# Metaformer block on one core: every load split into partition halves on two queues, identity and share packed with pixels, twelve early matmuls of zeros instead of nine, and the order of work drawn up anew

## The chip, the cores and the metric

The kernel runs on one core of a Trainium2 chip, in one launch. The metric is device microseconds (us) of that core, as the median of several executions. One further execution was recorded by the profiler; all rows below come from it. Engine names: PE is the matmul engine (PEld its weight loads), DVE the vector engine, ACT the scalar engine, POOL the GpSimd engine, SP the sync engine, which here only issues transfers.

## What is computed

`x` has 8 images of 24 channels and 64x64 pixels, float32. Cut to what matters:

```python
def _ln_c(v, eps=1e-06):                       # layer norm over the 24 channels of a pixel
    ...
    return (v - m) / jnp.sqrt(s + eps)
...
x = x + _L0_conv_ref(_ln_c(x))                 # x * (V / (V + 1e-6)), V: visits of a map of steps
t = _to_tokens(x)
t = t + _L0_ffn_ref(_ln_t(t), W1, b1, W2, b2)  # 24 -> 96 -> relu -> 24, operands in 5/2-bit float, sums in fp16
x = _from_tokens(t, x)
```

For a layer-normed input the channel mean of every pixel is zero but for rounding, so the map V is the same for all images. The kernel takes the factor V/(V+1e-6) as a constant input, called `share`, does the whole computation with it, and checks late (`unevenness`, `flag`) that the mean is indeed flat; a second pass that would be taken otherwise is skipped here.

## The kernel before

The pixels are cut into 8 groups, n = 0 to 7. A group is a tile of 128 partitions x 24 channels x 32 pixels (768 float32 to a partition, 384 KB). The whole input is loaded once and stays in SBUF.

**Loads.** SP issues eight loads, one per group, each over all 128 partitions (L329), and then one of weights and biases, `w1` to `b2`, 771 float32 to a partition (L330). ACT issues two small ones: the identity matrix `ident`, 128x128 float32, 64 KB (L548), and `share`, as large (L552). PE uses `ident` as the stationary operand for all sums over channels.

**Statistics.** A group goes through these steps. The channel sum is taken on DVE for groups 0 and 1 (`reduce_pixels`, L780), on PE for groups 2 and 3 (`sum_channels`, L573, six matmuls a group), and for groups 4 to 7 together by 24 matmuls in four parts (`sum_late_channels`, L583; its first part waits for all of groups 4 to 7). The program lists a float32 matmul once, and the profile lists it as two, so that six matmuls of a group are x12 in the profile. `take_sums` (L789, L791) brings PE's sums over. `centre` (DVE, L800) subtracts the mean, `square` (ACT, L415) squares, `sum_squares` (PE, L601, six matmuls a group) adds the squares up, `take_var` (DVE, L807) takes the result. From there small steps follow on 32 to 128 columns, for a unit of 1, 1, 2 and 4 groups: `first_std` (ACT, L422), `inverse_std` (DVE, L814), `conv_gain` (DVE, L826 to L831, three instructions), `second_std` (ACT, L428), `second_inverse` and `second_norm` (DVE, L843, L848).

**Feed-forward network.** `quantise` (DVE, L857) writes the normed group in 8 bits, `turn` (PE, L619) transposes it, `copy_turned` (ACT, L437) copies that, `first_layer` (PE, L634) runs three tiles, each followed by `round_hidden` (ACT, L446), `bias_relu` (DVE, L869) and `quantise_hidden` (DVE, L878). `second_layer` (PE, L656), `round_ffn` (ACT, L456) and `second_bias` (DVE, L886) end it. The weights are cast by six ACT instructions (`cast_weights`, L468 to L474).

**Sum and store.** `conv` multiplies the centred group by the gain, on POOL for groups 0, 1, 2, 4, 5, 6 (L362) and on DVE for 3 and 7 (L838). Transfers issued by POOL then add the pixels (L350), and for groups 0 to 4 the network's output too (L356); for groups 5 to 7 DVE adds that (`add_ffn`, L897). SP and ACT store (L316, L463).

**What sets the order.** Every engine runs a list of calls written out by hand (`first_groups` of each engine), in that order, and waits on semaphores in it. POOL's `conv` calls have extra waits that only place them in time (L373 to L391). PE runs nine matmuls of zeros (`WARM`, L757) before its first real work, and three more now and then (`keep_busy`, L662).

Of the kernel before, what the change touches and what calls it, by code (L numbers as in the profile page):

```python
# [35 lines left out]
P = 128  # L36
# [22 lines left out]
CB = 4  # L59
# [16 lines left out]
FIXED_AT = {name: sum(list(FIXED.values())[:i]) for i, name in enumerate(FIXED)}  # L76

HIDDEN_BUFS = 4
WARM = 9
# [59 lines left out]
def metaformer_block(nc, x, fixed_in, out):  # L139
    with ExitStack() as ctx:  # L140
# [10 lines left out]
        pixels = sb("pixels", [P, NG, C, GPIX], F32)  # L151
# [4 lines left out]
        fixed = sb("fixed", [P, sum(FIXED.values())], F32)  # L156

        def fixed_part(name):
            return fixed[:, FIXED_AT[name]:FIXED_AT[name] + FIXED[name]]

        ident, flat_share = fixed_part("ident"), fixed_part("share")
        w1_in, b1_in, b2_in = fixed_part("w1")[0:CQ], fixed_part("b1"), fixed_part("b2")
        w2_in = fixed_part("w2")
# [85 lines left out]
        pixels_in = [sem(f"pixels_in{n}") for n in range(NG)]  # L249
        ident_in = sem("ident_in")  # L250
        share_in = sem("share_in")
        weights_in = sem("weights_in")
# [21 lines left out]
        flat_pass, uneven_pass = PassSemaphores(sem, 0), PassSemaphores(sem, 1)  # L274

# [35 lines left out]
        def _(sp):  # L311
# [6 lines left out]
            def first_groups(s):  # L318
                store(s, 0)
                store(s, 1)  # L320
                store(s, 3)
                store(s, 2)
# [20 lines left out]
        def _(pool):  # L343
            def add_pixels(s, n):

                if n in CONV_ON_POOL:
                    pool.wait_ge(s.conv_pool, CONV_ON_POOL.index(n) + 1)
                else:
                    pool.wait_ge(s.conv_vector, CONV_ON_VECTOR.index(n) + 1)
                pool.dma_start(result[:, n], pixels[:, n], accum_op=ALU.add).then_inc(s.residual[n], 16)  # L350
# [21 lines left out]
            def first_groups(s):  # L372
                pool.wait_ge(s.norm2, 2)  # L373
                conv(s, 0)
                add_pixels(s, 0)
                pool.wait_ge(centred_vector, 6)
                conv(s, 1)
                add_pixels(s, 1)
                pool.wait_ge(s.hidden_q, 2)
# [3 lines left out]
                pool.wait_ge(s.ffn_out, 1)  # L383
                conv(s, 4)
                add_ffn_by_dma(s, 0)
                add_pixels(s, 4)
                pool.wait_ge(s.hidden_act, 7)
# [7 lines left out]
                add_pixels(s, 7)  # L395
                add_ffn_by_dma(s, 3)
                add_ffn_by_dma(s, 4)

# [11 lines left out]
        def _(act):  # L410
# [54 lines left out]
            def cast_weights():  # L465

                act.wait_ge(weights_in, 16)
# [20 lines left out]
            def first_groups(s):  # L488
                square(0)
                square(1)  # L490
                first_std(0)
                first_std(1)
                square(2)
                second_std(s, 0)
                second_std(s, 1)
                square(3)
                copy_turned(s, 0)
                cast_weights()
# [3 lines left out]
                first_std(2)  # L502
                square(6)
                round_hidden(s, 0, 1)
                square(7)
                second_std(s, 2)
                copy_turned(s, 1)
                round_hidden(s, 0, 2)
                first_std(3)
                round_hidden(s, 1, 0)  # L510
                round_hidden(s, 1, 1)
                round_ffn(s, 0)
                copy_turned(s, 2)
                round_hidden(s, 1, 2)
# [25 lines left out]
                round_hidden(s, 7, 0)  # L540
                round_hidden(s, 7, 1)
                round_ffn(s, 5)
# [24 lines left out]
        def _(pe):  # L567
            def sum_channels(n):

                i = sum(n >= hi for lo, hi in SUM_SETS)  # L570
                pe.wait_ge(pixels_in[n], 16)
                for c in range(0, C, CB):
                    last = nc.tensor.matmul(ps_channel[i][:, n - SUM_SETS[i][0]], ident, pixels[:, n, c:c + CB, :],  # L573
                                            start=(c == 0), stop=(c == C - CB))
                last.then_inc(sums_ready, 1)

            def sum_late_channels(part):

                if part == 0:
                    for n in range(4, NG):  # L580
                        pe.wait_ge(pixels_in[n], 16)
                for c in range(part * 6, (part + 1) * 6):
                    last = nc.tensor.matmul(ps_late_channels, ident, pixels[:, 4:NG, c, :],  # L583
# [100 lines left out]
            def first_groups(s):  # L684
                sum_channels(2)
                sum_channels(3)
                sum_squares(0)
# [13 lines left out]
                first_layer(s, 0, 1)  # L701
                turn(s, 1)
                sum_squares(4)
                sum_squares(5)
                first_layer(s, 0, 2)
                sum_squares(6)
                sum_squares(7)
                first_layer(s, 1, 0)
                first_layer(s, 1, 1)
                pe.wait_ge(second_weights, 1)  # L710
# [3 lines left out]
                first_layer(s, 1, 2)  # L714
                turn(s, 2)
                first_layer(s, 2, 0)
                first_layer(s, 2, 1)
                turn(s, 3)
                keep_busy(s, 1)
# [25 lines left out]
                keep_busy(s, 5)  # L745
                first_layer(s, 7, 1)
                second_layer(s, 5)
# [12 lines left out]
            pe.wait_ge(ident_in, 16)  # L760
# [7 lines left out]
        def _(dve):  # L768
# [8 lines left out]
            def reduce_pixels(n):  # L777

                dve.wait_ge(pixels_in[n], 16)
                link(nc.vector.tensor_reduce(groups_pixels(channel_sums, range(n, n + 1)),  # L780
                                             pixels[:, n].rearrange("p c s -> p s c"), AX_X, ALU.add))
# [13 lines left out]
            def centre(n):  # L795
# [3 lines left out]
                for lo, hi in channel_steps(n):  # L799
                    nc.vector.scalar_tensor_tensor(centred[:, n, lo:hi, :], group_values(channel_sums, n)[:, lo:hi, :],  # L800
                                                   -1.0 / C, pixels[:, n, lo:hi, :], ALU.mult,
# [14 lines left out]
            def conv_gain(s, u):  # L816

                if s is flat_pass:

                    dve.wait_ge(share_in, 16)  # L820
# [248 lines left out]
            def first_groups(s):  # L1069
# [15 lines left out]
                quantise(s, 0)  # L1085
                second_inverse(s, 1)
                second_norm(s, 1)
# [5 lines left out]
                take_var(2)  # L1093
                centre(7)
                inverse_std(2)
                conv_gain(s, 2)
                bias_relu(s, 0, 0)
                bias_relu(s, 0, 1)
                quantise_hidden(s, 0, 0, 2)
                second_inverse(s, 2)  # L1100
                conv(s, 3)
                bias_relu(s, 0, 2)
                second_norm(s, 2)
                quantise_hidden(s, 0, 2, 3)
                take_var(3)
                quantise(s, 2)
                inverse_std(3)
                bias_relu(s, 1, 0)
                conv_gain(s, 3)
                bias_relu(s, 1, 1)  # L1110
                second_bias(s, 0)
                quantise(s, 3)
                second_inverse(s, 3)
                quantise_hidden(s, 1, 0, 2)
                bias_relu(s, 1, 2)
                second_norm(s, 3)
                quantise_hidden(s, 1, 2, 3)
                bias_relu(s, 2, 0)
# [107 lines left out]
```

## Time and profile before

| quantity | value |
|---|---|
| time, median of 3 runs | 69.67 us (69.44 to 70.43) |
| time of the profiled execution | 69.31 us |
| its span, first to last instruction | 67.4 us |
| PE, DVE, ACT, POOL busy | 77%, 81%, 65%, 35% of the span |
| mean granted PE clock | 0.959 |
| DMA over the span | 12.05 MB, 179 GB/s on average |

How to read it: the time has 1.9 us outside the span. Busy shares are averages over a short front, in which the engines wait for the input, and a long back, in which they wait little. Views by stretch of time and the chain of waits tell these apart. All times of day below are counted from the span's start.

### The profile page before, as it was taken

What the parts mean: (1) busy time and instruction counts of PE and PEld (TensorE: products, weight loads), DVE (VectorE), ACT (ScalarE), POOL (GpSimd) and SP (SyncE); (2) the same over time, 40 slices, a digit from 0 to 9 for tenths busy, and PEclk for the clock granted to TensorE, in tenths of its full rate; (3) what the DMA queues carried; (4) which work ended last, traced back from release to release, by engine and by line L of the source; (5) the groups of instructions that cost most, each with busy time, mean ns of one, the idle gap of its engine ahead of it and who ended that gap; (6) DMA issues with size and microseconds to landing.
All of it is one profiled execution on the core that took longest, in us unless ns stands there. A gap on an engine that the chain in (4) does not pass through costs nothing.

```text
span 67.4 us, 1342 instructions
## 1 busy us (share of the span) xinstructions
PE 51.8 (77%) x468; PEld 38.1 (57%) x472; DVE 54.7 (81%) x113; ACT 43.7 (65%) x67; POOL 23.6 (35%) x25
## 2 busy tenths in 40 slices
PE   2970699999999999999458696988999699844000
PEld 1320699999999899986213562744727263643000
DVE  2049940998959999989999999999999899999900
ACT  2511350038384999708999999999999999435000
POOL 2000000000098950038959989584534350000000
PEclk9999658999999999999999999999999999999985
DMA  0899999100000949100399798999999999894771
GB/s 0 232 336 327 403 418 402 62 0 0 0 10 0 173 71 193 29 0 0 58 180 197 168 210 153 244 274 213 190 322 204 186 224 226 316 398 162 271 270 29
DMA packets 4761, 12.05 MB, mean 179 GB/s; under 512 B 528, under 2 KB 1040, under 8 KB 4752
## 3 DMA queue, kind: packets, MB, share of 16 engines
q0 software_dynamic: 1872, 5.11, 38.3%
q1 hardware_dynamic: 2448, 6.49, 25.6%
q10 hardware_dynamic: 432, 0.33, 1.6%
q8 instruction: 5, 0.08, 0.5%
q14 instruction: 4, 0.03, 0.2%
HBM read 3.67 MB, written 3.15 MB: 101 GB/s over the span
## 4 chain that ended last, share of the span: by engine, by line
PE 41%; ACT 20%; DVE 12%; issue 10%; DMA 8%; DVEq 2%; SPq 1%; ACTq 0%
ACT hidden_rounded L446 13%; PE ps_ffn L601 12%; DMA pixels<-in_x 8%; PE ps_ffn L583 8%; PE ps_ffn L573 7%; PE ps_hidden L634 5%; PE ps_hidden L601 4%; ACT ffn_rounded L456 4%; PE ps_ffn L656 3%; DVE hidden_act L869 3%; ACT packed_t L437 2%; DVE ffn_out L886 2%; DVE hidden_q L878 2%; DVE packed L857 1%; DVEq L279 1%
## 5 line engine op out<-in xcount | busy, mean ns | idle before, releaser
L446 ACT ACTIVATE hidden_rounded<-ps_hidden 128x1024 f16<-128x1024 f32 x24 | 24.2, 1064 | 0.0
L362 POOL TENSOR_TENSOR result<-centred,gain 128x768 f32<-128x768 f32 x6 | 11.0, 1830 | 24.2 <-DVE ps_values L848 17.6
L634 PE MATMUL ps_hidden<-packed_t,w1q 96*128 96x512 fp8e5 x48 | 14.1, 381 | 3.7 <-ACT packed_t L437 2.5
L869 DVE TENSOR_SCALAR hidden_act<-hidden_rounded,b1q 128x1024 f16<-128x1024 f16 x24 | 11.4, 480 | 0.0
L415 ACT ACTIVATE squares<-centred 128x768 f32<-128x768 f32 (+1 forms) x9 | 6.8, 764 | 4.4 <-DVE centred L800 4.4
L656 PEld LDWEIGHTS ps_ffn<-w2q,hidden_q 128*128 128x128 fp8e5 x168 | 7.8, 98 | 2.0 <-issue 0.6
L350 POOL DMA_DIRECT2D result<-pixels x8 | 8.0, 1046 | 2.6 <-POOL result L362 1.5
L878 DVE TENSOR_SCALAR hidden_q<-hidden_act 128x2048 uint16<-128x2048 uint16 (+1 forms) x16 | 8.8, 551 | 0.0
L601 PE MATMUL ps_ffn<-squares,fixed 128*128 128x128 f32 x72 | 8.8, 276 | 0.0
L601 PEld LDWEIGHTS ps_ffn<-squares,fixed 128*128 128x128 f32 x72 | 8.5, 192 | 0.3
L634 PEld LDWEIGHTS ps_hidden<-packed_t,w1q 96*128 96x128 fp8e5 x48 | 3.4, 97 | 8.8 <-ACT packed_t L437 3.6
L656 PE MATMUL ps_ffn<-w2q,hidden_q 128*128 128x96 fp8e5 x168 | 8.3, 206 | 0.1
L800 DVE SCALAR_TENSOR_TENSOR centred<-ps_values,pixels 128x768 f32<-128x768 f32 (+1 forms) x9 | 7.5, 863 | 0.1
L857 DVE TENSOR_TENSOR packed<-centred,ps_values 128x768 fp8e5<-128x768 f32 x8 | 7.4, 945 | 0.1
L573 PE MATMUL ps_ffn<-pixels,fixed 128*128 128x128 f32 x24 | 4.5, 372 | 2.7 <-DMA pixels<-in_x 2.7
L456 ACT ACTIVATE ffn_rounded<-ps_ffn 128x768 f16<-128x768 f32 x7 | 5.9, 848 | 1.0 <-PE ps_ffn L656 1.0
L356 POOL DMA_DIRECT2D result<-ffn_out x5 | 4.7, 939 | 4.4 <-DVE ffn_out L886 4.3
L573 PEld LDWEIGHTS ps_ffn<-pixels,fixed 128*128 128x128 f32 x24 | 4.4, 285 | 3.2 <-issue 3.2
L422 ACT ACTIVATE std<-square_sums,eps_c 128x32 f32<-128x32 f32 (+2 forms) x4 | 1.4, 345 | 6.9 <-DVE square_sums L807 6.9
L437 ACT ACTIVATE packed_t<-ps_turned 96x512 bf16<-96x512 bf16 x8 | 5.0, 621 | 1.3 <-PE ps_turned L619 1.3
L583 PE MATMUL ps_ffn<-pixels,fixed 128*128 128x128 f32 x48 | 5.7, 276 | 0.0
L583 PEld LDWEIGHTS ps_ffn<-pixels,fixed 128*128 128x128 f32 x48 | 5.5, 192 | 0.0
(54 smaller groups left out, 57.0 us busy)
## 6 DMA issues: line engine op xcount, KB each, us to landing
pixels<-in_x SPq DMA_DIRECT2D x8, 384.0 KB, 6.3
result<-pixels POOLq DMA_DIRECT2D x8, 384.0 KB, 5.2
out<-result SPq DMA_DIRECT2D x7, 384.0 KB, 2.9
result<-ffn_out POOLq DMA_DIRECT2D x5, 384.0 KB, 5.0
fixed<-in_fixed SPq DMA_DIRECT2D x1, 385.5 KB, 8.3
out<-result SPq DMA_DIRECT2D x1, 192.0 KB, 2.3
out<-result ACTq DMA_DIRECT2D x1, 192.0 KB, 2.9
fixed<-in_fixed ACTq DMA_DIRECT2D x2, 64.0 KB, 4.2
```

The source lines that it names most:

```text
L350: pool.dma_start(result[:, n], pixels[:, n], accum_op=ALU.add).then_inc(s.residual[n], 16)
L362: nc.gpsimd.tensor_tensor(result[:, n], centred[:, n], group_values(gain, n), ALU.mult).then_inc(s.conv_pool, 1)
L446: nc.scalar.activation(hidden_rounded[:, i % HIDDEN_BUFS], ps_hidden[:, i % 2], ACT.Copy).then_inc(s.hidden_rounded, 1)
L456: nc.scalar.activation(ffn_rounded[:, n % 2].rearrange("p (h j) b m -> p h (j b m)", h=2)[:, lo:hi], ffn_banks(n)[:, lo:hi, 0:JP * CQ], AC ...
L573: last = nc.tensor.matmul(ps_channel[i][:, n - SUM_SETS[i][0]], ident, pixels[:, n, c:c + CB, :], start=(c == 0), stop=(c == C - CB))
L583: last = nc.tensor.matmul(ps_late_channels, ident, pixels[:, 4:NG, c, :], start=(c == 0), stop=(c == C - 1))
L601: last = nc.tensor.matmul(ps_square[u][:, n - UNIT_START[u]], ident, squares[:, n, c * GPIX:(c + CB) * GPIX], start=(c == 0), stop=(c == C ...
L634: last = nc.tensor.matmul(ps_hidden[:, i % 2, b * BANK:(b + 1) * BANK], w1q[:, t * P:(t + 1) * P], packed_t[:, n % 2].bitcast(E5M2)[:, b:: ...
L656: last = nc.tensor.matmul(ffn_banks(n)[:, half, at * CQ:(at + 1) * CQ], hidden_q[:, n % 2, t, col * P:(col + 1) * P].bitcast(E5M2)[:, 0::2 ...
L857: nc.vector.tensor_tensor(packed[:, n % 2].rearrange("p j (c q) b -> p j c b q", q=Q), centred[:, n].rearrange("p c (j b q) -> p j c b q", ...
L869: nc.vector.tensor_scalar(hidden_act[:, n % 2, t], hidden_rounded[:, (n * TILES + t) % HIDDEN_BUFS], b1q[:, t:t + 1], 0.0, ALU.add, ALU.ma ...
L878: nc.vector.tensor_scalar(hidden_q[:, n % 2, lo:hi], hidden_act[:, n % 2, lo:hi].bitcast(U16), 1.0 / 256, None, ALU.mult).then_inc(s.hidde ...
```

## The change

1. The inputs are packed anew into nine loads: group 0 alone; group 1 with `ident` (896 float32 to a partition); group 2 with `share` (896); groups 3 to 7 alone; weights and biases (771). The tile `loaded` takes the place of `pixels` and `fixed`.
2. Each of the nine is issued in two halves, partitions 0 to 63 by SP and 64 to 127 by ACT. ACT issues all nine of its own before its first compute instruction. Every wait for a load is now for 32 instead of 16, and PE's wait for `ident` is the one for load 1.
3. `WARM` is 12 instead of 9.
4. The lists of calls of PE, ACT, DVE and POOL have calls in another order, POOL's placing waits are others, and SP stores group 2 before group 3. No compute instruction is added or removed but the three matmuls of zeros.

```diff
+LOADS = [["x0"], ["x1", "ident"], ["x2", "share"]] + [[f"x{n}"] for n in range(3, NG)] + [["w1", "w2", "b1", "b2"]]
...
-WARM = 9
+WARM = 12
...
+        load_done = [sem(f"load_done{i}") for i in range(len(LOADS))]
+        pixels_in = load_done[0:NG]
+        ident_in, share_in, weights_in = load_done[1], load_done[2], load_done[NG]
...
+        def load_half(eng, i, half):
+
+            rows = slice(half * P // 2, (half + 1) * P // 2)
+            eng.dma_start(loaded[rows, LOAD_AT[i]:LOAD_AT[i] + LOAD_WIDTH[i]], loads_in[i][rows]).then_inc(load_done[i], 16)
...
-            for n in range(NG):
-                sp.dma_start(pixels[:, n], x[n]).then_inc(pixels_in[n], 16)
-            sp.dma_start(fixed[:, FIXED_AT["w1"]:], fixed_in[:, FIXED_AT["w1"]:]).then_inc(weights_in, 16)
+            for i in range(len(LOADS)):
+                load_half(sp, i, 0)
...
             def first_groups(s):
-                pool.wait_ge(s.norm2, 2)
+                pool.wait_ge(s.scaled_var, 1)
                 conv(s, 0)
                 add_pixels(s, 0)
-                pool.wait_ge(centred_vector, 6)
+                pool.wait_ge(s.norm2, 2)
                 conv(s, 1)
                 add_pixels(s, 1)
-                pool.wait_ge(s.hidden_q, 2)
+                pool.wait_ge(s.hidden_act, 4)
                 conv(s, 2)
...
                 add_pixels(s, 6)
                 add_ffn_by_dma(s, 2)
-                add_pixels(s, 7)
                 add_ffn_by_dma(s, 3)
                 add_ffn_by_dma(s, 4)
+                add_pixels(s, 7)
...
-            act.dma_start(fixed[:, 0:FIXED_AT["share"]], fixed_in[:, 0:FIXED_AT["share"]]).then_inc(ident_in, 16)
-
+            for i in range(len(LOADS)):
+                load_half(act, i, 1)
             act.wait_ge(warm_ready, 1)
             nc.scalar.activation(table_warm[:], table_warm[:], ACT.Sqrt)
-            act.dma_start(fixed[:, FIXED_AT["share"]:FIXED_AT["w1"]],
-                          fixed_in[:, FIXED_AT["share"]:FIXED_AT["w1"]]).then_inc(share_in, 16)
-            act.wait_ge(ident_in, 16)
+            act.wait_ge(ident_in, 32)
...
             def first_groups(s):
                 sum_channels(2)
+                sum_squares(0)
                 sum_channels(3)
-                sum_squares(0)
                 sum_squares(1)
                 sum_late_channels(0)
...
                 centre(1)
+                take_var(0)
+                inverse_std(0)
+                conv_gain(s, 0)
                 take_sums(0)
+                second_inverse(s, 0)
+                take_var(1)
                 centre(2)
-                take_var(0)
-                centre(3)
-                inverse_std(0)
-                take_var(1)
-                conv_gain(s, 0)
                 inverse_std(1)
+                second_norm(s, 0)
                 conv_gain(s, 1)
-                second_inverse(s, 0)
-                second_norm(s, 0)
                 quantise(s, 0)
                 second_inverse(s, 1)
+                centre(3)
                 second_norm(s, 1)
                 quantise(s, 1)
                 take_sums(1)
```

What this does to the lists of instructions is shown at three places. The program's own list names a matmul once; the line numbers of the changed kernel are others.

PE from the matmuls of zeros to the sums of groups 4 to 7. In the kernel before, `fixed` is `ident`:

```order
L758 MATMUL ps_ffn<-warm 128x512 x9
L573 MATMUL ps_ffn<-pixels,fixed 128x128 x12
L601 MATMUL ps_hidden<-squares,fixed 128x128 x12
L583 MATMUL ps_ffn<-pixels,fixed 128x128 x18
L619 MATMUL ps_turned<-ident_bf,packed 96x128 x4
```

In the changed kernel, where L586 is `sum_channels`, L614 `sum_squares` and L596 `sum_late_channels`:

```order
L771 MATMUL ps_ffn<-warm 128x512 x12
L586 MATMUL ps_ffn<-loaded 128x128 x6
L614 MATMUL ps_hidden<-squares,loaded 128x128 x6
L586 MATMUL ps_ffn<-loaded 128x128 x6
L614 MATMUL ps_hidden<-squares,loaded 128x128 x6
L596 MATMUL ps_ffn<-loaded 128x128 x18
L632 MATMUL ps_turned<-ident_bf,packed 96x128 x4
```

The sum of group 0's squares now stands between the channel sums of groups 2 and 3; the number of matmuls up to the late sums is the same 24 beside the zeros.

DVE from the channel sum of group 1 on, kernel before:

```order
L780 TENSOR_REDUCE ps_values<-pixels 128x32
L800 SCALAR_TENSOR_TENSOR centred<-ps_values,pixels 128x768
L791 TENSOR_REDUCE ps_values<-ps_ffn 128x64
L800 SCALAR_TENSOR_TENSOR centred<-ps_values,pixels 128x768
L807 TENSOR_REDUCE square_sums<-ps_hidden 128x32
L800 SCALAR_TENSOR_TENSOR centred<-ps_values,pixels 128x768
L814 RECIPROCAL inv_std<-std 128x32
L807 TENSOR_REDUCE square_sums<-ps_hidden 128x32
```

The same place in the changed kernel, where L793 is the channel sum, L813 `centre`, L820 `take_var`, L804 `take_sums`:

```order
L793 TENSOR_REDUCE ps_values<-loaded 128x32
L813 SCALAR_TENSOR_TENSOR centred<-ps_values,loaded 128x768
L820 TENSOR_REDUCE square_sums<-ps_hidden 128x32
L827 RECIPROCAL inv_std<-std 128x32
L839 TENSOR_TENSOR gain<-loaded,inv_std 128x32
L841 SCALAR_TENSOR_TENSOR scaled_once<-gain,square_sums 128x32
L844 SCALAR_TENSOR_TENSOR scaled_var<-gain,scaled_once 128x32
L804 TENSOR_REDUCE ps_values<-ps_ffn 128x64
L856 RECIPROCAL inv_std<-std 128x32
L820 TENSOR_REDUCE square_sums<-ps_hidden 128x32
L813 SCALAR_TENSOR_TENSOR centred<-ps_values,loaded 128x768
```

The variance of group 0 and the small steps after it now stand ahead of the channel sums that PE makes for groups 2 and 3, and the centring of group 3 has moved far back.

ACT from its start, kernel before:

```order
L548 DMA fixed<-in_fixed 128x128
L551 ACT_TABLE_LOAD
L551 ACTIVATE table_warm<-table_warm 128x1
L552 DMA fixed<-in_fixed 128x128
L555 ACTIVATE ident_bf<-fixed 128x128
```

And in the changed kernel:

```order
L290 DMA loaded<-in_load 64x768
L290 DMA loaded<-in_load 64x896 x2
L290 DMA loaded<-in_load 64x768 x5
L290 DMA loaded<-in_load 64x771
L566 ACT_TABLE_LOAD
L566 ACTIVATE table_warm<-table_warm 128x1
L568 ACTIVATE ident_bf<-loaded 128x128
```

Nine issues of transfers now stand ahead of the table load, where one stood.

## Rows read from the trace of the kernel before

**Rows 1.** The page: busy tenths in 40 slices of 1.68 us.

```profile
PE   2970699999999999999458696988999699844000
DVE  2049940998959999989999999999999899999900
PEclk9999658999999999999999999999999999999985
```

**Rows 2.** Waits of DVE and PE: who waited for whom, us, times, longest.

```profile
DVE ps_values L780 <- DMA pixels<-in_x: 3.1, 1, 3.1
DVE ps_values L791 <- PE ps_ffn L573: 2.7, 1, 2.7
DVE ps_values L789 <- PE ps_ffn L583: 0.8, 1, 0.8
...
PE ps_ffn L573 <- DMA pixels<-in_x: 2.7, 1, 2.7
```

**Rows 3.** The chain that ended last, front: start us, us, what.

```profile
7.33 4.53 PE ps_ffn L573 x24
11.86 2.68 PE ps_hidden L601 x24
14.54 4.02 PE ps_ffn L583 x36
```

**Rows 4.** Issues of transfers: line, engine, count, KB each, us to landing.

```profile
pixels<-in_x SPq DMA_DIRECT2D x8, 384.0 KB, 6.3
result<-pixels POOLq DMA_DIRECT2D x8, 384.0 KB, 5.2
...
fixed<-in_fixed SPq DMA_DIRECT2D x1, 385.5 KB, 8.3
```

**Rows 5.** Stretches: length, PE, PEld, DVE, ACT, POOL busy, PEclk, DMA share, GB/s.

```profile
3.00:4.00 1.00, 1.00 (x4) 0.37 (x3) 0.00 (x0) 0.00 (x0) 0.00 (x0) 1.00 1.05 397
4.00:5.00 1.00, 0.64 (x3) 0.10 (x1) 0.68 (x1) 0.31 (x1) 0.00 (x0) 1.00 0.94 304
5.00:6.00 1.00, 0.00 (x0) 0.00 (x0) 0.96 (x2) 0.00 (x0) 0.00 (x0) 1.00 0.98 306
8.00:9.00 1.00, 1.00 (x7) 1.00 (x7) 0.97 (x2) 0.00 (x0) 0.00 (x0) 0.50 1.00 403
```

**Rows 6.** Timeline of the front: start us, us, instruction, idle time before it.

```profile
0.74 3.92 SPq L329 DMA_DIRECT2D pixels<-in_x  x8
1.19 1.28 ACT L551 ACT_TABLE_LOAD   x1 [1.19 <-PEq L1218]
1.23 3.41 PE L758 MATMUL ps_ffn<-warm 128*128 128x512 bf16 x9 [1.23 <-DVE warm L1169]
4.32 1.45 DVE L780 TENSOR_REDUCE ps_values<-pixels 128x32 f32<-128x768 f32 x1 [3.11 <-DMA pixels<-in_x]
...
4.70 0.48 SPq L330 DMA_DIRECT2D fixed<-in_fixed  x1
...
6.46 0.94 ACT L415 ACTIVATE squares<-centred 128x384 f32<-128x384 f32 x2 [1.72 <-DVE centred L800]
...
8.24 0.96 DVE L800 SCALAR_TENSOR_TENSOR centred<-ps_values,pixels 128x768 f32<-128x768 f32 x1
9.23 0.84 ACT L415 ACTIVATE squares<-centred 128x768 f32<-128x768 f32 x1 [1.84 <-DVE centred L800]
```

**Rows 7.** Timeline from the channel sums of groups 2 and 3 on.

```profile
11.90 0.43 DVE L791 TENSOR_REDUCE ps_values<-ps_ffn 128x64 f32<-128x256 f32 x1 [2.70 <-PE ps_ffn L573]
...
18.44 0.95 DVE L857 TENSOR_TENSOR packed<-centred,ps_values 128x768 fp8e5<-128x768 f32 x1
...
20.21 0.30 DVE L789 COPY ps_values<-ps_ffn 128x128 f32<-128x128 f32 x1 [0.82 <-PE ps_ffn L583]
```

**Rows 8.** Long stretches, columns as in rows 5.

```profile
20.20:64.00 43.80, 35.51 (x359) 24.08 (x362) 42.41 (x86) 36.12 (x51) 21.53 (x19) 1.00 0.75 179
...
40.00:50.00 10.00, 8.77 (x87) 4.87 (x86) 10.00 (x21) 10.00 (x14) 5.85 (x7) 1.00 0.99 230
```

**Rows 9.** Groups by line: busy us, mean ns of one.

```profile
L669 PE MATMUL ps_ffn<-warm 128*128 128x512 bf16 x15 | 4.2, 380 | 0.7 <-ACT ffn_rounded L456 0.5
```

**Rows 10.** Timeline of the end.

```profile
54.44 0.85 POOL L356 DMA_DIRECT2D result<-ffn_out  x1 [1.71 <-DVE ffn_out L886]
...
62.97 1.03 DVE L897 TENSOR_TENSOR result<-result,ffn_out 128x384 f32<-128x384 f32 x2
```

More of the change, by code:

```diff
@@ L75, with width @@
 FIXED = {"ident": P, "share": PIX, "w1": Q * HIDDEN, "w2": TILES * CQ, "b1": TILES, "b2": CQ}
-FIXED_AT = {name: sum(list(FIXED.values())[:i]) for i, name in enumerate(FIXED)}
+LOADS = [["x0"], ["x1", "ident"], ["x2", "share"]] + [[f"x{n}"] for n in range(3, NG)] + [["w1", "w2", "b1", "b2"]]
+def width(name):
+    return FIXED[name] if name in FIXED else C * GPIX
+LOAD_WIDTH = [sum(width(name) for name in load) for load in LOADS]
+LOAD_AT = [sum(LOAD_WIDTH[:i]) for i in range(len(LOADS))]
+LOADED = [name for load in LOADS for name in load]
+LOADED_AT = {name: sum(width(other) for other in LOADED[:i]) for i, name in enumerate(LOADED)}
 HIDDEN_BUFS = 4
-WARM = 9
+WARM = 12
 FILL = 3
@@ L148, in sem, with loaded_part @@
             return ctx.enter_context(nc.semaphore(name))
-        pixels = sb("pixels", [P, NG, C, GPIX], F32)
+        loaded = sb("loaded", [P, sum(LOAD_WIDTH)], F32)
+        def loaded_part(name):
+            return loaded[:, LOADED_AT[name]:LOADED_AT[name] + width(name)]
+        pixels = [loaded_part(f"x{n}").rearrange("p (c s) -> p c s", c=C) for n in range(NG)]
+        late_pixels = loaded[:, LOADED_AT["x4"]:LOADED_AT["x4"] + 4 * C * GPIX].rearrange("p (g c s) -> p g c s", g=4, c=C)
         centred = sb("centred", [P, NG, C, GPIX], F32)
@@ L154, in metaformer_block @@
         result = sb("result", [P, NG, C, GPIX], F32)
[L156 to L163, printed above, removed]
+        ident, flat_share = loaded_part("ident"), loaded_part("share")
+        w1_in, b1_in, b2_in = loaded_part("w1")[0:CQ], loaded_part("b1"), loaded_part("b2")
+        w2_in = loaded_part("w2")
         ident_bf = sb("ident_bf", [P, P], BF16)
@@ L491, in first_groups @@
                 first_std(0)
+                second_std(s, 0)
                 first_std(1)
+                cast_weights()
+                second_std(s, 1)
                 square(2)
-                second_std(s, 0)
-                second_std(s, 1)
+                copy_turned(s, 0)
                 square(3)
-                copy_turned(s, 0)
-                cast_weights()
                 square(4)
@@ L570, in sum_channels @@
                 i = sum(n >= hi for lo, hi in SUM_SETS)
-                pe.wait_ge(pixels_in[n], 16)
+                pe.wait_ge(pixels_in[n], 32)
                 for c in range(0, C, CB):
-                    last = nc.tensor.matmul(ps_channel[i][:, n - SUM_SETS[i][0]], ident, pixels[:, n, c:c + CB, :],
+                    last = nc.tensor.matmul(ps_channel[i][:, n - SUM_SETS[i][0]], ident, pixels[n][:, c:c + CB, :],
                                             start=(c == 0), stop=(c == C - CB))
@@ L580, in sum_late_channels @@
                     for n in range(4, NG):
-                        pe.wait_ge(pixels_in[n], 16)
+                        pe.wait_ge(pixels_in[n], 32)
                 for c in range(part * 6, (part + 1) * 6):
-                    last = nc.tensor.matmul(ps_late_channels, ident, pixels[:, 4:NG, c, :],
+                    last = nc.tensor.matmul(ps_late_channels, ident, late_pixels[:, :, c, :],
                                             start=(c == 0), stop=(c == C - 1))
@@ L713, in first_groups @@
                 second_layer(s, 0)
-                first_layer(s, 1, 2)
-                turn(s, 2)
                 first_layer(s, 2, 0)
                 first_layer(s, 2, 1)
+                keep_busy(s, 1)
                 turn(s, 3)
-                keep_busy(s, 1)
                 first_layer(s, 2, 2)
@@ L1153, in first_groups @@
                 quantise_hidden(s, 6, 2, 3)
+                flag()
                 bias_relu(s, 7, 1)
@@ L1157, in first_groups @@
                 bias_relu(s, 7, 2)
-                flag()
                 quantise_hidden(s, 7, 2, 3)
@@ L1213 @@
     fixed["b2"] = np.tile(np.repeat(np.asarray(L0_ffn_b2), Q), (P, 1))
-    arrays = {
-        "in_x": np.ascontiguousarray(xs.reshape(NG, P, C, GPIX)),
-        "in_fixed": np.ascontiguousarray(np.concatenate([fixed[name] for name in FIXED], axis=1)),
-    }
+    parts = {f"x{n}": xs.reshape(NG, P, C * GPIX)[n] for n in range(NG)} | fixed
+    arrays = {f"in_load{i}": np.ascontiguousarray(np.concatenate([parts[name] for name in load], axis=1))
+              for i, load in enumerate(LOADS)}
     nc = bacc.Bacc("TRN2", target_bir_lowering=False, num_devices=1)
```

80 lines of the change are left out of this document (39 added, 41 removed).

## The prediction, made before the changed kernel ran

> **What bounds the kernel now.** I read the page's busy slices first. DVE is at 9 or more tenths in nearly every slice from the eleventh on, and below that in the front; PE's granted clock falls to 5 and 6 tenths in the fifth and sixth slice [rows 1]. The long stretches say the same in numbers: from 20.2 to 64.0 us DVE is busy 42.4 of 43.8 us, and in 40 to 50 ACT is at 10.0 of 10.0 and the DMA engines at 0.99 too [rows 8]. So the back is full, with DVE as its bound, and whatever starts it earlier ends it earlier by nearly as much. The waits then show that DVE's idle time lies in the front: 3.1 us for the pixels of group 0, 2.7 us for PE's channel sums of groups 2 and 3, 0.8 us for those of groups 4 to 7; PE waits 2.7 us for pixels [rows 2].
>
> The chain of waits gives the front in order. PE runs its zeros until 4.64, sits idle until group 2 is in at 7.33, and from there has no gap: sums of groups 2 and 3 in 4.53 us, two groups of squares in 2.68, three parts of the late sums in 4.02 [rows 3, 6]. The first 24 matmuls have the shape of the next 24, and take 1.85 us longer. In 8 to 9 us the granted clock is 0.50, the 1.2 GHz level, after an idle stretch of 2.7 us [rows 5, 6]. DVE takes the late sums at 20.21 [rows 7]. That instruction is my marker: ahead of it PE is the bound, behind it DVE.
>
> **Loads.** The bytes stay: 8 x 384 + 385.5 + 2 x 64 KB = 3.67 MB. In 8 to 9 us they flow at 403 GB/s with the DMA engines at 1.00, so a second queue adds no rate there; in 4 to 6 us only 305 flow at a share of 0.94 to 0.98, while the small loads of ACT's queue mix in [rows 5]. What the packing changes is the order and the number of small rows (512 bytes each before, none now). Group 0 was first and landed by 4.32; it no longer shares the engines with 64 KB of `ident`, and I take 3.95. Group 1 with `ident` is 459 KB, 1.15 us at 400 GB/s: 5.1. Group 2 with `share` the same: 6.25, where group 2 alone came at 7.33. Groups 3 to 7 follow 0.98 us apart, the last at 11.15; weights at 12.1, where they now land at 4.70 + 8.3 = 13.0 [rows 4, 6]. The other bound is that the mix of two queues keeps the whole load at 305 GB/s: then group 2 is in at 7.2, group 7 at 13.7 and the weights at 15.0. I choose near 400, since the slow stretch coincides with the small rows.
>
> **ACT's issues.** SP needs 3.92 us for eight issues, 0.49 each [rows 6]. Nine on ACT take from 0.75 to about 4.9 instead of one ahead of the table load; then 1.28 us of table load and 0.5 us for the two small activations: ACT is free at 6.6. Its squares of group 0 ran at 6.46, so with DVE 0.35 us earlier ACT still runs them at about 6.6 to 7.5. This costs nothing as long as PE wants them only at 7.6 (below). If that cover were gone, the price is the delay itself, up to 0.4 us.
>
> **Three more matmuls of zeros.** The fillers of the same shape cost 4.2 / 15 = 0.28 us each [rows 9], so the zeros end at 4.64 + 0.84 = 5.5, at most at 5.9 with the 0.38 of the first nine. PE's idle stretch before group 2 is then 0.4 to 0.8 us instead of 2.7, and I expect no fall of the granted clock: 1.85 us saved [rows 3, 6].
>
> **PE's front at the full clock.** One group of six written matmuls is 2.68 / 2 = 1.34 us [rows 3]. Channel sums of group 2: 6.25 to 7.6. Squares of group 0: to 8.95. Group 3 (in at 7.2): to 10.3. Squares of group 1 need DVE and ACT: DVE ends its centring at 9.20 - 0.3 = 8.9, ACT squares it by 9.8 [rows 6], so they run 10.3 to 11.65. Late sums then start at 11.65 instead of 14.54, with group 7 landed at 11.15. Four parts and the turn of group 0 take 5.6 us: 17.3.
>
> **DVE's front.** In the kernel before, everything from `take_sums` to the second `quantise` fills 11.90 to 19.39 without a wait, 7.49 us [rows 7]. Of this 0.43 is `take_sums`, four instructions are 0.95 each, and 14 small ones share the other 3.26, 0.23 each. In the new order the variance of group 1 waits for PE's 11.65; behind it stand 8 of the small ones and all four large ones: 11.65 + 1.9 + 3.8 = 17.35. `cast_weights` now stands ahead of `second_std` of group 1 on ACT: weights at 12.1, six casts of 1.4 us, done near 13.9 beside DVE's gains and `quantise`. With weights at 15.0 it would end at 16.4, and hold DVE by about one us. So the late sums are taken at about 17.5 against 20.21: **2.7 us earlier**.
>
> **The back.** The lists of the back hold the same instructions, and DVE's 42.4 us do not change. `keep_busy` on PE behind an earlier `flag` gains nothing: DVE is busy with group 6 meanwhile. POOL's first product moves from 18.5 to near 11, which spreads its transfers; the last addition of pixels, for group 7, moves behind the last addition of network output, issued at 54.44 [rows 10], so at about 52.7 in the new time. It lands 5.2 us later by the median [rows 4], 57.9, and DVE wants it at 62.97 - 2.7 = 60.3: hidden, with 2.4 us to spare. I set all this at zero; up to 0.3 us of DVE's 1.4 us of gaps in the back might close.
>
> **Sum.** Own time 69.31 - 2.7 = 66.6 us. The median of the runs is 0.36 above the profiled execution, so 67.0 in the metric. Bounds of its own case: group 2 and ACT 0.6 later than I take (gain 2.1, 67.6), or the wait for late sums at the earliest plus 0.5 of closed gaps (gain 3.3, 66.4).
>
> **Rivals.** *A. The halves serialize (slower).* If the 64-partition halves of the two queues got in each other's way so that only about half of 403 GB/s flow, group 7 would land at 2 + 3.28 MB / 0.2 = 18.4 us instead of 12, the late sums would start there and not at 14.54, and the end would move by +3.9: 73.5. It turns to a loss once group 7 lands after 14.5, that is below 262 GB/s. For it: 305 GB/s is what the trace shows while both queues are active; against it: DMA share stays near 1 then, and the small rows explain part. Chance 0.10.
>
> The Trainium skill, page "DMA: Bandwidth & Descriptors", section "Rules for kernel authors", says of transfers to disjoint partition halves that one should not bother, since they serialize on the same 16 engines; its page "SBUF — State Buffer", section "Can I just issue two DMAs to hit both halves?", measured only 6% over a single half. Read strictly, that is rival A; read as sharing of engines, it is my case, in which the second queue brings no rate. No row of the kernel before has two large loads on two queues.
>
> *B. Both queues mix at 305 GB/s.* Group 2 at 7.2, late sums wait for group 7 at 13.7, and are taken at 19.3: gain 0.9, 68.8. Chance 0.14.
>
> *C. The clock falls all the same.* Then 4 groups of matmuls lose up to 1.85 us again: gain 0.9 to 1.2, 68.6. For it: only the gap's length differs. Chance 0.08.
>
> *D. The back takes it.* DMA engines at 0.99 in 40 to 50: if the additions by transfer and not DVE set the pace there, or the moved addition of group 7 lands after 60.3, the gain shrinks to nothing or less: 69 to 70. Against it: the chain of waits has no such transfer. Chance 0.10.
>
> **How the numbers follow.** Forecast 0.58. A, B, C and D hold the other 0.42. What this kernel's measurement tells from no change is about 2%, so below 68.3 or above 71.1 us. Faster: the forecast and a third of B, C and D, 0.68. Same: the rest of these, 0.21. Slower: A and a little of D, 0.11. The range for 8 in 10 is 66.0 to 69.2: it takes in B and C, and leaves out A and half of D.
>
> **What would show it.** Right: group 2 in by about 6.3 (start of PE's channel sums), PEclk near 1.0 throughout the front, late sums starting near 11.7, taken near 17.5, ACT's first squares near 6.6, DMA near 400 GB/s from 3 us on. Wrong: loads still flowing after 13 us (A, B); PE at 0.5 once more (C); new waits of DVE for transfers behind 50 us, or for POOL (D). Should the first squares start past 7.5, the nine issues on ACT cost more than I allow.

## The result, and the profile after

| | before | after |
|---|---|---|
| time, median | 70.44 us (10 runs, 69.41 to 71.88) | 71.60 us (10 runs, 70.92 to 73.19) |
| profiled execution | 69.31 us | 71.07 us |
| span | 67.4 us | 69.3 us |

The ratio is 1.024, with a 95% interval of 1.017 to 1.031: the change makes the kernel slower by about 2.4%. The forecast was 67.0 us and a range of 66.0 to 69.2. The kernel before has faster and slower executions (on the chip of e1 to e4, 5 of 20 at 67.7 to 68.3 us and the others at 69.1 to 71.5; on that of e9 to e11, 3 of 11 at 69.1 to 69.8 and the others at 70.5 to 71.5), so each ratio below compares the faster ones of both kernels, while the medians beside it are over all executions.

The page, busy tenths in slices of 1.73 us, shows where [rows 1] changed:

```profile
PE   2993089999999999997777789797999779942000
DVE  2019960179997999997999999999999999999700
...
PEclk9999955999999999999999999999999999999975
DMA  0899999990290390000089699699999959999761
```

The transfers of the front fill eight slices, where they filled six and a tenth of the seventh, and the granted clock still falls, a slice later. The stretches give the rate (length, PE, PEld, DVE, ACT, POOL busy, PEclk, DMA share, GB/s), to be held against [rows 5]:

```profile
3.00:4.00 1.00, 1.00 (x4) 0.36 (x3) 0.00 (x0) 0.00 (x0) 0.00 (x0) 1.00 1.08 278
4.00:5.00 1.00, 1.00 (x3) 0.30 (x2) 0.06 (x1) 0.00 (x0) 0.00 (x0) 1.00 1.03 222
8.00:9.00 1.00, 0.06 (x1) 0.09 (x1) 0.97 (x2) 0.99 (x5) 0.00 (x0) 0.74 1.06 255
9.00:10.00 1.00, 1.00 (x5) 1.00 (x6) 0.84 (x1) 0.41 (x2) 0.00 (x0) 0.50 1.02 264
12.00:13.00 1.00, 1.00 (x12) 1.00 (x11) 0.00 (x0) 0.00 (x0) 0.00 (x0) 1.00 1.03 295
14.00:15.00 1.00, 1.00 (x11) 1.00 (x10) 0.83 (x4) 0.00 (x0) 0.00 (x0) 1.00 1.02 281
```

The load never gets near 403 GB/s. The DMA engines are at a share of 1.02 to 1.08 in these rows: they are as busy as before, and move about two thirds of the bytes. The timeline of the front, with the issues and ACT ([rows 6] before):

```profile
0.74 5.65 SPq L290 DMA_DIRECT2D loaded<-in_load  x9
0.75 5.98 ACTq L290 DMA_DIRECT2D loaded<-in_load  x9
...
6.76 1.28 ACT L566 ACT_TABLE_LOAD   x1 [6.76 <-issue]
...
8.36 0.92 ACT L430 ACTIVATE squares<-centred 128x384 f32<-128x384 f32 x2
...
16.59 0.52 ACT L483 ACTIVATE w1q<-loaded 96x384 fp8e5<-96x384 f32 x1
...
21.62 0.30 DVE L802 COPY ps_values<-ps_ffn 128x128 f32<-128x128 f32 x1 [0.45 <-PE ps_ffn L596]
```

And the chain that ended last (start us, us, what), as in [rows 3]:

```profile
2.22 6.59 DMA loaded<-in_load
8.81 0.14 issue
8.95 2.90 PE ps_ffn L586 x12
11.84 1.43 PE ps_hidden L614 x12
13.27 1.34 PE ps_ffn L586 x12
14.61 1.34 PE ps_hidden L614 x12
15.95 4.02 PE ps_ffn L596 x36
```

There is no gap in PE's work from 8.95 on, so once group 2 is in, no later load holds PE up here. Group 2 is in at 8.81 instead of 7.2. PE had waited 3.07 us for it, and its first 24 matmuls take 2.90 + 1.43 = 4.33 us where 2.68 are possible. The late sums start at 15.95 instead of 14.54 and are taken at 21.62 instead of 20.21: the marker of the prediction moves by +1.41. From the marker to DVE's last sum it is 42.91 us (64.53) against 42.76 (62.97, [rows 7, 10]), and from there to the span's end 0.3 more: 1.41 + 0.15 + 0.3 is the 1.9 us of the spans.

### The profile page after: what moved, and what is told of

Its sections match the earlier page's. It is cut to its first block, busy times and chain, and to the rows that moved or that the text cites. A ratio compares the mean times of both kernels' runs of the same rounds, so it can differ in the third digit from the quotient of the medians.

```text
span 69.3 us, 1355 instructions
## 1 busy us (share of the span) xinstructions
PE 52.9 (76%) x471; PEld 37.8 (55%) x475; DVE 55.0 (79%) x113; ACT 43.8 (63%) x67; POOL 24.4 (35%) x25
## 4 chain that ended last, share of the span: by engine, by line
PE 41%; ACT 18%; DVE 10%; issue 10%; DMA 10%; ACTq 2%; DVEq 2%
ACT hidden_rounded L461 15%; PE ps_ffn L614 12%; DMA loaded<-in_load 10%; PE ps_ffn L596 8%; PE ps_ffn L586 6%; PE ps_hidden L647 6%; PE ps_ffn L669 5%; PE ps_hidden L614 4%; DVE ffn_out L899 3%; DVE hidden_q L891 3%; ACT packed_t L452 2%; DVE hidden_act L882 2%; ACTq L290 2%; DVE result L910 1%; DVEq L295 1%
## 5 line engine op out<-in xcount | busy, mean ns | idle before, releaser
L461 ACT ACTIVATE hidden_rounded<-ps_hidden 128x1024 f16<-128x1024 f32 x24 | 23.6, 1029 | 0.0
L365 POOL DMA_DIRECT2D result<-loaded x8 | 8.4, 1118 | 1.8 <-POOL result L377 1.5
L614 PEld LDWEIGHTS ps_ffn<-squares,loaded 128*128 128x128 f32 x72 | 8.7, 192 | 0.4
L614 PE MATMUL ps_ffn<-squares,loaded 128*128 128x128 f32 x72 | 8.9, 276 | 0.0
L813 DVE SCALAR_TENSOR_TENSOR centred<-ps_values,loaded 128x768 f32<-128x768 f32 (+1 forms) x9 | 7.5, 857 | 0.1
L586 PE MATMUL ps_ffn<-loaded 128*128 128x128 f32 x24 | 4.4, 353 | 3.1 <-DMA loaded<-in_load 3.1
L586 PEld LDWEIGHTS ps_ffn<-loaded 128*128 128x128 f32 x24 | 4.1, 261 | 3.5 <-issue 3.5
L793 DVE TENSOR_REDUCE ps_values<-loaded 128x32 f32<-128x768 f32 x2 | 2.9, 1464 | 3.7 <-DMA loaded<-in_load 3.7
L596 PE MATMUL ps_ffn<-loaded 128*128 128x128 f32 x48 | 5.7, 276 | 0.0
L771 PE MATMUL ps_ffn<-warm 128*128 128x512 bf16 x12 | 4.6, 568 | 1.2 <-DVE warm L1182 1.2
```

The costliest lines, as they stand in the source:

```text
L365: pool.dma_start(result[:, n], pixels[n], accum_op=ALU.add).then_inc(s.residual[n], 16)
L461: nc.scalar.activation(hidden_rounded[:, i % HIDDEN_BUFS], ps_hidden[:, i % 2], ACT.Copy).then_inc(s.hidden_rounded, 1)
L596: last = nc.tensor.matmul(ps_late_channels, ident, late_pixels[:, :, c, :], start=(c == 0), stop=(c == C - 1))
L614: last = nc.tensor.matmul(ps_square[u][:, n - UNIT_START[u]], ident, squares[:, n, c * GPIX:(c + CB) * GPIX], start=(c == 0), stop=(c == C ...
```

## Experiments

Eleven runs. Each is read at two places: the rate of the load in 8 to 9 us, and the marker.

**Whole loads, one queue (e1).** All nine loads over 128 partitions, by SP alone; packing, orders and 12 zeros as in the changed kernel.

```diff
-            eng.dma_start(loaded[rows, LOAD_AT[i]:LOAD_AT[i] + LOAD_WIDTH[i]], loads_in[i][rows]).then_inc(load_done[i], 16)
+            eng.dma_start(loaded[:, LOAD_AT[i]:LOAD_AT[i] + LOAD_WIDTH[i]], loads_in[i]).then_inc(load_done[i], 16)
...
-            for i in range(len(LOADS)):
-                load_half(act, i, 1)
```

> The changed kernel with its nine loads whole (128 partitions) and all on SP; ACT issues no load. Orders of work, packing and 12 matmuls of zeros stay. Theory 'halves on two queues slow the load': packets of 3072 bytes go back from some 0.17 us to 0.12 us, the load back from 250 to 300 GB/s to about 400, group 2 in by about 6.4 us, late sums start near 11.8 instead of 15.95, ACT's table load back near 1.2 us; the clock does not fall; time near 67.5, faster than the kernel before by 2 to 3 us. Rival 'the packing or the new order costs it': the load stays under 320 GB/s, or it is fast and the time still is above 69.5.

```profile
5.00:6.00 1.00, 0.85 (x4) 0.20 (x2) 0.97 (x3) 0.31 (x1) 0.00 (x0) 1.00 1.04 228
8.00:9.00 1.00, 1.00 (x7) 1.00 (x8) 0.76 (x1) 0.21 (x1) 0.00 (x0) 0.72 0.98 387
9.00:10.00 1.00, 1.00 (x7) 1.00 (x6) 0.00 (x0) 0.63 (x1) 0.00 (x0) 0.50 1.06 427
```

Median 68.69 against 69.82 us; ratio 1.004 (0.997 to 1.011). The rate comes back to 387 to 427 GB/s, but only from 7 us on; in 5 to 6 it is 228. Group 2 lands at 7.76, not at 6.4, and in the profiled execution (70.19 us) the clock falls. So the load was named rightly, and three of the numbers that I hung on it were not, the time of 67.5 among them: there is a slow stretch even with whole loads and without small rows.

**Whole loads, alternating over the two queues (e2).**

```diff
+            for i in range(0, len(LOADS), 2):
+                load_whole(sp, i)
...
+            for i in range(1, len(LOADS), 2):
+                load_whole(act, i)
```

> Whole loads of 128 partitions, the even ones issued by SP and the odd ones by ACT. If two queues as such slow the engines (switching between rings), the load stays at 250 to 300 GB/s and the time near 71. If only the 64-partition blocks do, it flows near 400 GB/s, weights land by 12.5 to 13.5 us and the time is within 1 us of the kernel with all loads on SP; load 0 and 1 would share the engines, so group 0 would land later, near 4.9.

```profile
8.00:9.00 1.00, 1.00 (x11) 1.00 (x11) 1.00 (x1) 0.34 (x1) 0.00 (x0) 1.00 1.04 412
9.00:10.00 1.00, 1.00 (x11) 1.00 (x11) 0.96 (x2) 0.00 (x0) 0.00 (x0) 1.00 1.03 406
```

Median 67.85 us, 2.8% under the median of 69.82 of the kernel before; the ratio is 0.996 (0.989 to 1.003), so by the ratio it is no gain over the kernel before. Two queues as such cost no rate: it is 394 to 419 GB/s in every full microsecond from 3 to 11.

**Halves, one queue (e3).** Both 64-partition halves of each load issued by SP.

```diff
             for i in range(len(LOADS)):
-                load_half(sp, i, 0)
+                for half in range(2):
+                    load_half(sp, i, half)
```

> The halves of 64 partitions as in the changed kernel, but both issued by SP, one after the other: one queue. If the blocks of 64 partitions are the cause, each half alone reaches only half of the partitions' side and the load stays at 200 to 300 GB/s, time 71 or above. If the two queues are the cause, it flows near 400 GB/s, held back only by 18 issues at 0.45 to 0.6 us, time 67.5 to 69.

```profile
8.00:9.00 1.00, 0.14 (x1) 0.17 (x2) 0.97 (x2) 0.04 (x1) 0.00 (x0) 1.00 1.03 252
9.00:10.00 1.00, 1.00 (x8) 1.00 (x9) 0.55 (x1) 0.41 (x1) 0.00 (x0) 0.71 1.02 255
```

Median 71.98 us, ratio 1.060 (1.047 to 1.073). One queue with the block halves is as slow as two. It is not SP's issuing that holds the rate down: the second half of group 7 is issued at 10.28 and lands 6.14 us later, so the queue is full. The first row is that half, the second the late sums, which wait for it:

```profile
10.28 6.14 DMA loaded<-in_load
16.55 4.26 PE ps_ffn L595 x36
```

**Odd and even partitions (e4).** Two queues and 64 partitions each as in the changed kernel, but every second one.

```diff
-            rows = slice(half * P // 2, (half + 1) * P // 2)
+            rows = slice(half, P, 2)
```

> Two queues as in the changed kernel, 64 partitions each, but SP loads the even and ACT the odd partitions instead of lower and upper block. If contiguous blocks of 64 are the cause (engines crowding on one part of the partitions), the load gets faster, 350 to 400 GB/s, and the time falls to 68 to 69.5; if it is two queues or the halved size of a transfer, it stays at 250 to 300 GB/s and near 71.5.

```profile
8.00:9.00 1.00, 0.47 (x4) 0.50 (x5) 0.97 (x2) 0.99 (x4) 0.00 (x0) 1.00 1.04 409
9.00:10.00 1.00, 1.00 (x9) 1.00 (x9) 0.40 (x1) 1.00 (x3) 0.00 (x0) 0.73 1.03 412
```

The rate is back at 409 to 412 GB/s from 8 us on. So neither the number of queues, nor the 64 rows of a transfer, nor their doubled count holds the rate down there: it is that the 64 partitions are one contiguous block. The time does not follow. The median, 70.97 us (ratio 1.047, 1.026 to 1.067), is a miss against 68 to 69.5: in 5 to 7 us the load runs at 231 and 240 GB/s, no faster than with the blocks (251 and 280), group 2 comes only at 8.39, the clock falls after the wait of 2.17 us, and the marker is at 21.43, 0.19 before the changed kernel's. The page shows one price that the odd and even rows keep, the issues with 64 partitions of groups 1 and 2:

```profile
loaded<-in_load SPq DMA_DIRECT2D x2, 224.0 KB, 4.3
loaded<-in_load ACTq DMA_DIRECT2D x2, 224.0 KB, 5.9
```

ACT's halves land 5.9 us after their issue by the median and SP's 4.3, and a split load is in only with its later half. So e4 settles the rate of the later loads, and not why group 2 is late.

**Halves in the kernel before (e8).** The old orders, 9 zeros, `ident` and `share` first on ACT; only the nine large loads are split.

```diff
+            rows = slice(half * P // 2, (half + 1) * P // 2)
+            for n in range(NG):
+                eng.dma_start(pixels[rows, n], x[n][rows]).then_inc(pixels_in[n], 16)
```

> The kernel before, with only its eight pixel loads and the load of weights split into lower and upper 64 partitions on SP and ACT; identity and share stay first on ACT, orders and 9 zeros stay. Theory 'the halves alone slow it': load at 250 to 300 GB/s, group 2 in at 8.8 to 9.5, group 7 near 15.5, late sums held until then, time 71.5 to 73. Rival 'the halves hurt only with the new order': within 1 us of the kernel before.

```profile
8.00:9.00 1.00, 0.43 (x2) 0.46 (x3) 1.00 (x3) 0.60 (x2) 0.00 (x0) 1.00 1.03 261
9.00:10.00 1.00, 1.00 (x7) 1.00 (x7) 1.00 (x1) 0.34 (x1) 0.00 (x0) 1.00 1.08 261
```

Its chain, for group 2 and its sums:

```profile
2.88 5.56 DMA pixels<-in_x
8.44 0.14 issue
8.57 5.46 PE ps_ffn L579 x24
```

Median 72.98 us against 69.45 for the kernel before (4 runs at 71.29 to 73.78, no interval given). As expected, 261 GB/s. The marker is at 22.45 against 20.21, so the splitting alone costs 2.2 us in the front, more than the whole change does there (1.41), since the rest of the change gives some back: 1.24 us are group 2's arrival (8.44 against 7.20) and 0.93 the channel sums of groups 2 and 3 (5.46 against 4.53). The late sums start at 16.77 without a wait; that group 7 would hold them was expected and did not happen. The rest of the medians' 3.5 us is not the load's front: from the marker to the last sum it is 43.56 us instead of 42.76, with the granted clock at 0.66 in 40 to 42. One warning on reading: the row of the granted clock shows 1.00 in 9 to 14 us, while 24 matmuls take 5.46 us where e5 below takes 2.92. Here the pace of the matmuls tells of the fall, and the clock's row does not.

**Twelve zeros in the kernel before (e5).**

```diff
-WARM = 9
+WARM = 12
```

> The kernel before with 12 matmuls of zeros instead of 9, nothing else. In its trace the zeros end at 4.64, group 2 is in at 7.3 and the granted clock is 0.5 from 7.3 to 10.7. Theory 'the idle gap lets the clock fall': the gap shrinks to about 1.4 to 2 us, the clock stays at full level in more of the executions, and the median moves from near 69.8 towards 67.8, where the fast executions of the kernel before lie. Rival 'the fall does not hang on the zeros': the times spread as before, median near 69.8.

```profile
1.23 5.30 PE L758 MATMUL ps_ffn<-warm 128*128 128x512 bf16 x12 [1.23 <-DVE warm L1169]
7.32 2.36 PE L573 MATMUL ps_ffn<-pixels,fixed 128*128 128x128 f32 x19 [0.79 <-DMA pixels<-in_x]
...
18.59 0.30 DVE L789 COPY ps_values<-ps_ffn 128x128 f32<-128x128 f32 x1 [0.81 <-PE ps_ffn L583]
```

Median 67.96 against 69.45 us, ratio 0.981 (0.976 to 0.985): faster by 2% with one number changed (the interval reaches from 1.5 to 2.4%). The twelve zeros took 5.30 us, 0.44 each, where nine took 3.41, 0.38 each; PE's wait for group 2 is 0.79 us instead of 2.70, less than the 1.4 to 2 that I expected, the 24 channel-sum matmuls take 2.92 us instead of 4.53 in the chain, and the marker stands at 18.59, 1.62 earlier; the last sum too, 61.33 against 62.97.

**Nine zeros with whole alternating loads (e6).**

```diff
-WARM = 12
+WARM = 9
```

> Whole loads alternating over two queues (67.85 us before), with 9 matmuls of zeros instead of 12. If the three extra ones keep the clock, it now falls in most executions and the median rises by 1 to 2 us, to 69 to 70. If the earlier group 2 (7.2 us, no late ones) alone does it, the median stays near 67.9.

```profile
1.23 3.47 PE L770 MATMUL ps_ffn<-warm 128*128 128x512 bf16 x9 [1.23 <-DVE warm L1181]
7.51 2.26 PE L585 MATMUL ps_ffn<-loaded 128*128 128x128 f32 x9 [2.81 <-DMA loaded<-in_load]
```

Median 69.61 against 69.45 us, ratio 0.998 (0.994 to 1.002). The wait is 2.81 us again, the granted clock is 0.50 in 8 to 10, and the marker stands at 20.37, where the same loads with 12 zeros had 18.57. Packing, two queues with whole loads and the new orders together are worth nothing that can be measured here without the three matmuls.

**Nineteen zeros in the changed kernel (e9).** The block halves stay.

```diff
-WARM = 12
+WARM = 19
```

> The changed kernel as it is, halves on two queues, with 19 matmuls of zeros instead of 12: they end near 7.4 us instead of 5.88, and group 2 comes at 8.8 as before. If the fallen clock costs the changed kernel 1.6 us (its 24 real matmuls after the wait took 4.3 us where 2.7 are possible), the clock now stays, the late sums are taken near 20.0 instead of 21.6, and the time is near 69.5 to 70, about the kernel before; what is left of the loss is the late arrival. If the clock does not count there, time stays near 71.5.

```profile
9.28 0.46 PE L586 MATMUL ps_ffn<-loaded 128*128 128x128 f32 x2 [1.95 <-DMA loaded<-in_load]
```

```profile
5.46 10.16 DMA loaded<-in_load
15.62 0.14 issue
15.76 4.25 PE ps_ffn L596 x36
```

The first fence is the timeline, the second the chain that ended last. The clock stays (1.00 in every stretch of the front), PE's sums are done earlier, and the time is 71.41 us all the same (4 runs; the kernel before has 70.75 on this chip; ratio 1.029, 1.020 to 1.038). I had expected 69.5 to 70. The wait that takes the place of the clock is the load of group 7: the first part of the late sums waits for it, and it lands at 15.62. The marker is at 21.67, as in the changed kernel (21.62). The slow load has two prices there that lie side by side, the late group 2 with its fallen clock, and the late group 7; to take away one leaves the other.

**Loads 0 to 3 on SP, 4 to 8 on ACT once load 0 is in (e7, and again e11).** Whole loads, 12 zeros, new orders; the table load comes first on ACT again.

```diff
-            for i in range(len(LOADS)):
-                load_half(sp, i, 0)
+            for i in range(4):
+                load_whole(sp, i)
...
+            act.wait_ge(load_done[0], 16)
+            for i in range(4, len(LOADS)):
+                load_whole(act, i)
```

> Loads 0 to 3 whole on SP; ACT loads its table first, waits for load 0, and then issues loads 4 to 8 whole. Group 0 then lands near 3.8 instead of 5.2, group 2 near 6.3 if the slow stretch at 5 to 7 us comes from many loads queued on one ring, near 7.5 if it comes anyway. By the working of the prediction (marker 43.9 us ahead of the last sum) the late sums are taken near 17.6 and the time is 66.8 to 67.2; with the slow stretch 67.8 to 69.

> Loads 0 to 3 on SP, 4 to 8 on ACT after load 0, 12 zeros, new order: once more, beside the same loads with the old order on the same chip. 67.2 to 68.0 us.

The chain of e7:

```profile
1.65 5.35 DMA loaded<-in_load
7.00 0.14 issue
7.14 1.58 PE ps_ffn L586 x12
...
12.73 4.02 PE ps_ffn L596 x36
```

Medians 67.69 and 67.52 us, against 69.45 and 70.75; ratios 0.973 (0.966 to 0.979) and 0.971 (0.964 to 0.977). This is the best version of the study, 2.7 to 2.9% faster than the kernel before and, across chips, 5 to 6% faster than the changed kernel. Most of it is what the twelve zeros alone gave on the same chip (67.96 us in e5). The forecasts were 66.8 to 67.2 us, or 67.8 to 69 with the slow stretch; the medians lie between. Group 2 lands at 7.00, not 6.3: the load runs at 423 GB/s in 3 to 4, and at 304 in 5 to 6. A shorter queue on SP does not remove the slow stretch.

**The old orders with these loads (e10).** As e7, with every engine's list of calls and POOL's placing waits of the kernel before.

```diff
             def first_groups(s):
                 sum_channels(2)
-                sum_squares(0)
                 sum_channels(3)
+                sum_squares(0)
                 sum_squares(1)
```

> The kernel with loads 0 to 3 on SP and 4 to 8 on ACT and 12 zeros, but with the lists of calls of the kernel before on every engine. If the new order brings nothing (PE bounds the front, and both orders have the same 24 matmuls ahead of the late sums), the time is within 0.5 us of the same loads with the new order, and the stretch from the marker to the last sum is 42.75 instead of 42.9 us. If the new order is worth 1 us or more, this is 68.7 or above.

The marker, in e10 and in e11:

```profile
18.31 0.30 DVE L802 COPY ps_values<-ps_ffn 128x128 f32<-128x128 f32 x1 [0.81 <-PE ps_ffn L596]
```

```profile
18.27 0.30 DVE L802 COPY ps_values<-ps_ffn 128x128 f32<-128x128 f32 x1 [0.45 <-PE ps_ffn L596]
```

Medians 68.16 (e10) and 67.52 us (e11), ratios 0.982 (0.974 to 0.990) and 0.971 (0.964 to 0.977) against the same runs of the kernel before. The intervals overlap, and the profiled executions say the reverse (spans 65.4 and 65.8 us, last sums at 61.05 and 61.18). In these, PE starts on group 2 at 7.04 and 7.00, and the marker follows 11.27 us later in both: the new order brings it no earlier. From the marker to the last sum it is 42.74 us with the old orders and 42.91 with the new, as I had expected. The 0.64 us between the medians is a little over the 0.5 I had allowed. Whether the new orders are worth some 0.5 us with fast loads stays open; they are not worth the 1 us or more that I had named.

## Why the prediction was wrong

**The step that failed is "Loads": "I choose near 400, since the slow stretch coincides with the small rows".** The changed kernel loads at 222 to 298 GB/s. Group 2 came at 8.81 instead of 6.25, the weights are in only at 16.6 instead of 12.1, and even my other bound, 305 GB/s, was too high for all of the load. I took a rate measured with 128-partition transfers over to 64-partition blocks. No row of the kernel before had such a block, and a range between 305 and 403 was no bound for it. e1, e2, e3 and e4 settle what the rate in 8 to 10 us hangs on: whole loads on one or two queues 387 to 427 GB/s, blocks on one queue 252 to 255, on two 255 to 264, odd and even partitions on two 409 to 412. For the time, e2, e7 and e11 show that whole loads take the loss away (67.5 to 67.9 us), and e4 that a full rate from 7 us on does not, as long as group 2 comes late. How much of group 2's lateness is the block, the split into two halves or the slow stretch of e1 and e4 stays open.

The Trainium skill, page "SBUF — State Buffer", section "Door 1: The DMA port swizzle (why `[64,N]` ≈ `[32,N]`)", says that partitions 0 to 63 reach only 8 of 16 ports. The trace agrees in that blocks on one queue run at 0.62 of the whole load's rate (255 to 412), more than the half that 8 of 16 would suggest, and e4, where each transfer has rows in both blocks, is at full rate from 7 us on. That the ports are the mechanism is the page's account; the runs show only which set of partitions is slow.

The two rivals that I had kept apart, B (slow mix, 0.14) and C (the clock falls, 0.08), came together, because C follows from B: a later group 2 lengthens the very wait that lets the clock fall. Rival A, the halves in each other's way, came nearest to the mechanism and had too low a chance. Its price of 73.5 was for 201 GB/s, and it named the wrong wait: group 7 ahead of the late sums, where the changed kernel has no gap. That wait comes in e9, with the clock kept, and in e3.

**ACT's issues.** Nine took 5.98 us, 0.66 each, not 0.49; the table load began at 6.76 and the squares at 8.36 instead of 6.6. The cover that I had named, PE's start on group 2, moved back too (8.95 and then 11.84 for the squares), so this cost nothing. With the load as forecast, PE would have wanted the squares at 7.6 and ACT, as it ran, had them at 8.36 + 0.92 = 9.28: by these numbers an estimated 1.7 us late, not up to 0.4. The term was mis-sized and stayed hidden.

**Zeros.** Their end, 5.88 against a forecast of 5.5 to 5.9, was right, in part by luck: the same twelve took 4.65 us here, 4.32 in e10 and 5.30 in e5, and with that alone the gap behind them moves by up to 1 us. The gap behind them was 3.07 us and not 0.4 to 0.8, for the load. The price of the fall was about right: forecast 1.85, measured 1.65 in the changed kernel (4.33 - 2.68) and 1.61 between e5 and the kernel before (4.53 - 2.92).

**PE's front** at 1.34 us per group, and the late sums' way to the marker (5.67 us both before and after), were right. **The back**, set at zero, was +0.15 to DVE's last sum and +0.3 from there to the end. The 0.15 goes with the orders: from the marker to the last sum it was 42.74 to 42.76 us with the old ones (the kernel before, e5, e10) and 42.90 to 42.91 with the new ones (the changed kernel, e1 to e4, e6, e7, e11), over markers from 18.3 to 22.5. The exceptions are e9 with 42.98 and e8 with 43.56. In e9 a wait of 0.18 us for the addition of group 7's pixels is in it: of the 2.4 us to spare that I had given this transfer, nothing was left there.

**The sum.** The marker was forecast at 17.5 and came at 21.62: 4.1 us too late. Of these 2.7 are group 2's arrival (8.95 against 6.25 for PE's start) and 1.65 the clock; 0.2 come back, since the marker followed the start of the late sums by 5.67 us and not by the 5.85 of the forecast. With whole loads (e11) it came at 18.27; the 0.8 that is left there is the slow stretch of the load, group 2 at about 7.0 against 6.25.

## What to carry to other kernels

Before a load is split, ask which partitions each piece covers: a block of 64 was slow here on one queue and on two, while 64 rows taken every second partition ran at the full rate once the first loads were in. Even so the odd and even rows gained little time, since the first load that PE waits for came only 0.4 us earlier; with whole loads it came 1.1 to 1.9 us earlier, and the time fell. And where PE waits for its first input, count the idle time between its warming matmuls and the first real one: three more matmuls of zeros were worth 1.5 us in e5, and without them packing, whole loads on two queues and new orders together gave nothing (e6).

## What was not expected

- DMA share does not tell slow from fast: it was 1.01 to 1.08 at 251 to 298 GB/s in the changed kernel, and 1.02 to 1.04 at 406 to 419 in e2. Busy engines moved two thirds of the bytes.
- Whole loads whose first four stand on SP's queue have a slow stretch between 4 and 7 us, 228 to 358 GB/s in e1 and e7, and differing from one execution to the next (e10, the same loads as e7, had 356 in 5 to 6, e7 304). The alternating loads of e2 had none. I had put it down to the small rows of `ident` and `share`, but e1 and e7 have none of these. The cause was not found.
- The clock stayed over PE's wait for group 2 in six profiled executions, with waits of 0.48 (e11), 0.61 (e7), 0.79 (e5), 1.34 (e2), 1.49 (e10) and 1.95 us (e9, after 19 zeros). It fell in seven, with waits of 2.05 (e1), 2.17 (e4), 2.52 (e3), 2.70 (the kernel before), 2.81 (e6), 3.07 (the changed kernel) and 3.33 us (e8, by the pace of the matmuls). Each is one execution.
